# Reordering the engine programs of a fused retention and feed-forward block: feed-forward product ahead of the query rotation, first norm's transposes two chunks later

**Profiler page.** How to read it: one execution, slowest core, us unless ns; L and a number is a source line. 1 busy time by engine, 2 the same in 40 slices (tenths; PEclk the granted TensorE clock), 3 DMA queues, 4 the chain that set the end, 5 groups by cost and what they waited for, 6 DMA issues and landing times.

```text
span 898.4 us, 28973 instructions
## 1 busy us (share of the span) xinstructions
PE 777.6 (87%) x11533; PEld 628.3 (70%) x11533; DVE 628.2 (70%) x1286; ACT 608.1 (68%) x1858; POOL 572.1 (64%) x628
## 2 busy tenths in 40 slices
PE   4676899997989979799898979979798997979876
PEld 3565777786767867677676767757676776868655
DVE  6655578886885858677685966768588575858465
ACT  4334577875876858587586767858586775758864
POOL 3645677875775757577575766767577575757631
PEclk9878899999998999899998999999899999999987
DMA  9311111111211202111111211112121111112000
GB/s 327 81 25 34 28 38 38 38 41 36 55 37 37 52 20 61 36 38 46 48 44 25 63 36 32 50 30 56 33 57 38 34 40 24 45 37 53 25 9 28
DMA packets 66693, 42.12 MB, mean 47 GB/s; under 512 B 38264, under 2 KB 56192, under 8 KB 66560
## 3 DMA queue, kind: packets, MB, share of 16 engines
q1 hardware_dynamic: 65840, 39.48, 17.1%
q10 hardware_dynamic: 720, 0.80, 0.3%
HBM read 10.89 MB, written 4.20 MB: 17 GB/s over the span
## 4 chain that ended last, share of the span: by engine, by line
PE 65%; DVE 16%; ACT 9%; issue 6%; POOL 2%; DMA 1%; ACTq 0%; DVEq 0%; POOLq 0%
PE ring L289 34%; PE O_E L289 12%; PE outs L289 8%; PE ring L304 7%; ACT N L663 4%; DVE N L994 3%; DVE y_lo L1003 3%; DVE swapped L950 2%; PE O_O L289 2%; ACT normed L623 2%; DVE sin_k L967 2%; DVE rot_k L964 2%; POOL gn_rstd L1237 1%; ACT y_hi L682 1%; ACT h2T L698 1%
## 5 line engine op out<-in xcount | busy, mean ns | idle before, releaser
L1244 POOL TENSOR_TENSOR y<-y,gate 128x512 f32<-128x512 f32 x123 | 162.3, 1340 | 166.9 <-ACT y L676 166.8
L669 ACT ACTIVATE gate<-ring 128x512 f32<-128x512 f32 x128 | 76.1, 601 | 75.4 <-PE ring L289 67.1
L974 DVE TENSOR_TENSOR A<-ring,consts 128x256 f32<-128x256 f32 x128 | 48.2, 418 | 99.9 <-PE ring L289 99.5
L1237 POOL TENSOR_TENSOR gn_rstd<-gn_var,minus_half 128x8 f32<-128x8 f32 x64 | 105.4, 1647 | 5.0
L1221 POOL TENSOR_TENSOR qT<-qT,swapped 128x512 f32<-128x512 f32 x64 | 83.2, 1300 | 39.2 <-DVE swapped L950 39.2
L1003 DVE TENSOR_TENSOR y_lo<-y,y_hi 128x512 fp32r<-128x512 f32 x126 | 105.1, 873 | 1.1 <-ACT y_hi L682 1.1
L1227 POOL TENSOR_TENSOR rot_k<-rot_k,sin_k 128x256 f32<-128x256 f32 x128 | 100.6, 807 | 4.7 <-DVE sin_k L967 4.4
L289 PE MATMUL ring<-hT_hi,wg_hi 128*128 128x512 f32 x128 | 54.9, 429 | 54.6 <-DVE delta L1029 53.3
L945 DVE TENSOR_TENSOR turned<-ring,rotary_q 128x512 f32<-128x512 f32 x64 | 44.2, 690 | 81.3 <-PE ring L289 81.2
L988 DVE TENSOR_TENSOR S<-ring,S 128x512 f32<-128x512 f32 x112 | 77.2, 690 | 29.7 <-PE ring L289 27.6
L676 ACT ACTIVATE y<-ring,gn 128x512 f32<-128x512 f32 x126 | 91.9, 777 | 5.3 <-DVE y_lo L1003 4.1
(11 more groups left out here) (176 smaller groups left out, 2523.1 us busy)
## 6 DMA issues: line engine op xcount, KB each, us to landing
v<-v_odd SPq DMA_DIRECT2D x128, 128.0 KB, 2.3
k_odd<-rot_k SPq DMA_DIRECT2D x128, 64.0 KB, 2.1
X<-in_x SPq DMA_DIRECT2D x16, 256.0 KB, 4.1
out<-X SPq DMA_DIRECT2D x15, 256.0 KB, 2.6
key_tables<-in_const SPq DMA_DIRECT2D x7, 256.0 KB, 7.8
rotary_q<-in_const_q SPq DMA_DIRECT2D x2, 512.0 KB, 8.3
N<-in_w_qkT SPq DMA_DIRECT2D x1, 512.0 KB, 4.9
N<-in_w_vT SPq DMA_DIRECT2D x1, 512.0 KB, 6.6
```

The costliest lines, as they stand in the source:

```text
L669: e.activation(gate[:, n % 2, :], bank_of["gate", n][:, :], ACT.Silu).then_inc(sem["gate"])
L1237: e.tensor_tensor(gn_rstd[:, i % 2, :, :].rearrange("p e a -> p (e a)"), gn_var[:, i % 2, :, :].rearrange("p e a -> p (e a)"), minus_half[ ...
L1244: e.tensor_tensor(y[:, n % NY, :], y[:, n % NY, :], gate[:, n % 2, :], ALU.mult).then_inc(sem["y"])
```

**Starting point.**

| | us |
|---|---|
| median of 3 runs | 900.05 (898.12 to 904.43) |
| the profiled execution, its own time | 900.26 |
| its span in the profile | 898.4 |
| TensorE busy | 777.6 (87%) |
| VectorE busy | 628.2 (70%) |
| ScalarE busy | 608.1 (68%) |
| GpSimd busy | 572.1 (64%) |
| mean granted clock of TensorE | 0.943 of full speed |

**Task.**

```python
def attn(x):                                  # x: (8, 1024, 128)
    q, k = rotary(x @ Wq.T), rotary(x @ Wk.T) # 8 heads x 64
    v, g = x @ Wv.T, x @ Wg.T                 # 8 heads x 128
    scores = (q @ k.T) * D ** -0.5 * decay    # causal, gamma_h ** (t - s)
    o = scores @ v
    o = (o - mean(o)) * rsqrt(var(o) + EPS) * gn_weight + gn_bias
    return (o * silu(g)) @ Wo.T

def ffn(x):
    x_prev = shift_one_token(x)
    xr, xk = mu_r * x + (1 - mu_r) * x_prev, mu_k * x + (1 - mu_k) * x_prev
    return sigmoid(xr @ W_r.T) * (square(relu(xk @ W_k.T)) @ W_v.T)

sa, ca, ga, sb, cb, gb = split(silu(c) @ w_mod)   # |ga|, |gb| at least 0.25
x = x + ga * attn(layernorm(x) * (1 + ca) + sa)
x = x + gb * ffn(layernorm(x) * (1 + cb) + sb)
```

**Patch.** Only the order of stages in the engines' programs changes, and the step in which some are issued; the instructions are the same.

- VectorE: `ffn_product` of a group moves from the end of the step to ahead of `rotate_q`; `full_h` moves from `step + 8` to `step + 6` and also ahead of `rotate_q`; `residual` moves ahead of the later `norm_heads`; `mod_gates` and `split_w_k` move to the end of the loop body, `split_w_k` one step later.
- TensorE: the first norm's `transpose_n(g, 0)` moves from `step + 8` to `step + 6` (two chunks later) and from behind the projections to ahead of `project_out`.
- ScalarE: the first norm's apply moves ahead of `round_y`, its rounding from `step + 8` to `step + 7`. GpSimd: `low_h` from `step + 10` to `step + 9`.
- First chunks: `rotate_k` of chunks 3 to 6 comes ahead of the norms on VectorE and ahead of `rotate_q` on GpSimd, `EARLY` is 4 instead of 5, and `project_k` of chunks 0 and 1 comes at the end of TensorE's step.
- Last groups: the feed-forward stages of group `LAST - 2` get steps of their own, `mix_delta(LAST - 1)` comes one step earlier, `mix_shift(LAST - 1)` and `round_mix(LAST - 1)` stand elsewhere, and `project_ffn_k(LAST - 1)` is issued inside the loop.

```diff
--- before.py
+++ after.py
@@ -34,7 +34,7 @@
 PJ, PW = GC // PARTS, W // PARTS
 LAST_HEADS = 2 * NCHUNK - 2, 2 * NCHUNK - 1
 
-AHEAD, EARLY = 3, 5
+AHEAD, EARLY = 3, 4
 
 SEMAPHORES = (
     "A_E", "A_O", "attend", "cond", "const", "const_q0", "const_q1", "cos_k", "cos_q", "delta", "ffn_out",
@@ -530,6 +530,8 @@
 
             mod_columns()
             for step in steps:
+                for _ in due(step - 68, 1, 1):
+                    project_ffn_k(LAST - 1)
                 for i in due(step - 5, 1, NCHUNK):
                     turn_heads(i)
                 for i in due(step, 1, NCHUNK):
@@ -542,24 +544,30 @@
                     recall(i)
                 for i in due(step, 1, NCHUNK):
                     state(i)
-                for g in due(step - 14, GC, LAST - 1):
+                for g in due(step - 14, GC, LAST - 2):
                     project_r(g)
+                for _ in due(step - 65, 1, 1):
+                    project_r(LAST - 2)
+                for g in due(step + 6, GC, NGROUP, AHEAD):
+                    transpose_n(g, 0)
                 for i in due(step - 6, 1, NCHUNK - 1):
                     project_out(2 * i)
                 for i in due(step - 6, 1, NCHUNK - 1):
                     project_out(2 * i + 1)
-                for g in due(step - 14, GC, LAST - 1):
+                for g in due(step - 14, GC, LAST - 2):
                     project_ffn_k(g)
-                for g in due(step - 15, GC, LAST - 1):
+                for _ in due(step - 65, 1, 1):
+                    project_ffn_k(LAST - 2)
+                for g in due(step - 15, GC, LAST - 2):
                     project_ffn_out(g)
-                for g in due(step - 12, GC, LAST - 1):
+                for _ in due(step - 66, 1, 1):
+                    project_ffn_out(LAST - 2)
+                for g in due(step - 12, GC, LAST - 2):
                     transpose_n(g, 1)
                 for m in due(step + 4, 1, NCHUNK):
                     project_q(m)
-                for i in due(step + 2, 1, NCHUNK):
+                for i in due(step + 2, 1, NCHUNK, 2):
                     project_k(i)
-                for g in due(step + 8, GC, NGROUP, AHEAD):
-                    transpose_n(g, 0)
                 for g in due(step - 9, GC, LAST):
                     turn_out(g)
                 for i in due(step + 1, 1, NCHUNK):
@@ -572,11 +580,14 @@
                     mod_gates()
                 for g in due(step + 5, GC, AHEAD):
                     transpose_n(g, 0)
+                for _ in due(step - 63, 1, 1):
+                    transpose_n(LAST - 2, 1)
                 for _ in due(step - 66, 1, 1):
                     transpose_n(LAST - 1, 1)
                 for i in due(step + 1, 1, NCHUNK):
                     project_v(i, 0)
-            project_ffn_k(LAST - 1)
+                for i in due(step + 2, 1, 2):
+                    project_k(i)
             project_r(LAST - 1)
             last_turn_out()
             last_out(0)
@@ -793,30 +804,40 @@
                     norm_apply(g, 1)
                 for _ in due(step - 65, 1, 1):
                     norm_apply(LAST - 1, 1)
-                for g in due(step - 13, GC, LAST - 1):
+                for g in due(step - 13, GC, LAST - 2):
                     act_r(g)
+                for _ in due(step - 64, 1, 1):
+                    act_r(LAST - 2)
+                for g in due(step + 9, GC, NGROUP, AHEAD):
+                    norm_apply(g, 0)
                 for i in due(step - 4, 1, NCHUNK - 1):
                     round_y(2 * i)
                 for i in due(step - 4, 1, NCHUNK - 1):
                     round_y(2 * i + 1)
-                for g in due(step - 11, GC, LAST - 1):
+                for g in due(step - 11, GC, LAST - 2):
                     modulate2(g)
-                for g in due(step + 9, GC, NGROUP, AHEAD):
-                    norm_apply(g, 0)
-                for g in due(step + 8, GC, NGROUP, AHEAD):
+                for g in due(step + 7, GC, NGROUP, AHEAD):
                     round_h(g)
-                for g in due(step - 12, GC, LAST - 1):
+                for g in due(step - 12, GC, LAST - 2):
                     round_mix(g)
-                for g in due(step - 13, GC, LAST - 1):
+                for _ in due(step - 64, 1, 1):
+                    round_mix(LAST - 2)
+                for g in due(step - 13, GC, LAST - 2):
                     act_k(g)
+                for _ in due(step - 64, 1, 1):
+                    act_k(LAST - 2)
                 for i in due(step + 2, 1, NCHUNK):
                     copy_v(i, 1)
                 for _ in due(step, 1, 1):
                     round_w_k()
+                for _ in due(step - 66, 1, 1):
+                    round_mix(LAST - 1)
                 for i in due(step - 3, 1, NCHUNK):
                     gate_silu(2 * i)
                 for i in due(step - 3, 1, NCHUNK):
                     gate_silu(2 * i + 1)
+                for _ in due(step - 62, 1, 1):
+                    modulate2(LAST - 2)
                 for _ in due(step - 65, 1, 1):
                     modulate2(LAST - 1)
                 for i in due(step + 2, 1, NCHUNK):
@@ -831,8 +852,6 @@
                     scale_head(2 * i)
                 for i in due(step - 3, 1, NCHUNK - 1):
                     scale_head(2 * i + 1)
-                for _ in due(step - 67, 1, 1):
-                    round_mix(LAST - 1)
             act_k(LAST - 1)
             last_scale(0)
             last_scale(1)
@@ -1120,48 +1139,58 @@
                     norm_stats(g, 0)
                 for i in due(step, 1, NCHUNK):
                     add_state(i)
+                for i in due(step + 2, 1, EARLY + 3, 3):
+                    rotate_k(i)
                 for i in due(step - 1, 1, EARLY):
                     norm_heads(i, 0)
                 for i in due(step - 1, 1, EARLY):
                     norm_heads(i, 1)
+                for g in due(step + 6, GC, NGROUP, AHEAD):
+                    full_h(g)
+                for g in due(step - 15, GC, LAST - 2):
+                    ffn_product(g)
+                for _ in due(step - 66, 1, 1):
+                    ffn_product(LAST - 2)
+                for _ in due(step - 67, 1, 1):
+                    mix_shift(LAST - 1)
                 for m in due(step + 4, 1, NCHUNK):
                     rotate_q(m)
-                for g in due(step + 8, GC, NGROUP, AHEAD):
-                    full_h(g)
                 for i in due(step - 5, 1, NCHUNK - 1, NCHUNK - GC):
                     last_gate(2 * i + 1)
-                for _ in due(step - 1, 1, 1):
-                    mod_gates()
+                for _ in due(step - 65, 1, 1):
+                    split_mix(LAST - 2)
                 for _ in due(step + 4, 1, 1):
                     split_w("w_v", raw_vc, wv)
                 for g in due(step + 5, GC, AHEAD, 1):
                     full_h(g)
-                for i in due(step + 2, 1, NCHUNK):
+                for i in due(step + 2, 1, 3):
                     rotate_k(i)
+                for i in due(step + 2, 1, NCHUNK, EARLY + 3):
+                    rotate_k(i)
+                for g in due(step - 9, GC, LAST):
+                    residual(g)
                 for i in due(step - 1, 1, NCHUNK, EARLY):
                     norm_heads(i, 0)
                 for i in due(step - 1, 1, NCHUNK, EARLY):
                     norm_heads(i, 1)
-                for g in due(step - 9, GC, LAST):
-                    residual(g)
                 for _ in due(step - 65, 1, 1):
                     norm_stats(LAST - 1, 1)
                 for i in due(step - 5, 1, NCHUNK - 1):
                     low_y(2 * i)
                 for i in due(step - 5, 1, NCHUNK - 1):
                     low_y(2 * i + 1)
-                for g in due(step - 12, GC, LAST - 1):
+                for g in due(step - 12, GC, LAST - 2):
                     mix_shift(g)
-                for g in due(step - 13, GC, LAST - 1):
+                for _ in due(step - 64, 1, 1):
+                    mix_shift(LAST - 2)
+                for g in due(step - 13, GC, LAST - 2):
                     split_mix(g)
-                for g in due(step - 15, GC, LAST - 1):
-                    ffn_product(g)
-                for _ in due(step - 67, 1, 1):
-                    mix_shift(LAST - 1)
-                for _ in due(step - 1, 1, 1):
-                    split_w_k()
                 for _ in due(step - 67, 1, 1):
                     split_mix(LAST - 1)
+                for _ in due(step - 1, 1, 1):
+                    mod_gates()
+                for _ in due(step - 2, 1, 1):
+                    split_w_k()
             last_heads(0)
             last_heads(1)
             last_residual(0)
@@ -1278,11 +1307,15 @@
             at.wait_ge("small_consts", 2)
             norm_rstd(0, 0)
             for step in steps:
+                for i in due(step + 4, 1, EARLY + 3, 3):
+                    rotate_k(i)
```

(16 more changed lines are left out.)

**Outcome.** The kernel now needs 9.9% less time.

| | before | changed |
|---|---|---|
| median of the runs, us | 899.98 | 811.97 (810.48 to 813.04) |
| the profiled execution, its own time, us | 900.26 | 813.04 |
| its span in the profile, us | 898.4 | 811.2 |
| TensorE busy, us | 777.6 | 745.9 (92%) |
| mean granted clock | 0.943 | 0.977 |

The ratio of the times is 0.9014 (95% interval 0.8977 to 0.9052), 88 us less.

The account below looks back on a forecast made before the run. TensorE was taken to bound the steady part. From 900: 53 off for the stall, 6 back, 15 off for clock, 5 for residual, 2 for last groups, 5 back for new waits, giving 836 us, range 815 to 865.

Parts of the forecast that it names:

- Main cause of the measured gain: Steady part: TensorE's gate product waits for the bank VectorE's feed-forward product frees last; moving it takes off 53 us.
- What the stall would turn into: Steady part, after the move: TensorE next meets sin_k and the norms, 0 to 0.7 us a time, about 6 back.
- The clock: Slices behind the stalls: the stall lowers the clock, some 30 us over the kernel; half counted, 15 off.
- The first chunks: Start of the kernel: the sum holds no term for its new orders.
- Transposes and residual: Residual ahead of norms saves 5 us; moved transposes and rounding meeting a query rotation add about 5 of new waits.
- The last groups: End of the kernel: the shorter last groups save perhaps 2 us.
- The side on which it might have ended slower: Other three steps of a group: full_h and earlier residual each bring waits near 1.5 us; near 915; slower chance 0.03.

Follow-up runs that it names:

- the product half way: The kernel before with VectorE's feed-forward product placed between the key rotation and the head norms; 849.54 us, ratio 0.9413.

**Why the prediction was wrong in size.**

The forecast was 836 us with a range of 815 to 865; the kernel took 811.97, faster than the range allows. The direction, the main cause and its place were right; the sum was 24 us short.

**Main cause of the measured gain: right.** The forecast was that VectorE's feed-forward product, issued last in its step, held a PSUM bank that TensorE's gate product wanted, 53.3 us over 12 times, and that ahead of the query rotation it would fit into time in which VectorE idles. With this one move the kernel took 824.09 us instead of 901.04: 77 of the 88 us. Put back alone in the changed kernel, it took 882.29 us instead of 811.97. Of the 66 to 72 us that the forecast gave as the other engines' busy time between 300 and 400 us, the 72 was TensorE's own weight load; the other engines had 66 to 70.

**What the stall would turn into: wrong by its whole size.** The forecast put back 6 us for waits on the key rotation and the head norms that TensorE would meet next. There were none: with the product alone moved, TensorE's idle time in the eleven middle groups fell from 61.8 to 12.7 us, by 49.1, against 48.8 us that it had waited there for the product. The estimate had been 0 to 0.7 us a time, and its lower end is what happened. Nor was it foreseen that a late feed-forward key product in the last groups would wait 1.6 us instead of 5.1.

**The clock: right in mechanism, somewhat small in size.** The forecast read some 30 us of lower clock in the slices behind two stalls and counted half, 15, without a row for the halving. With the product alone moved the granted clock of the middle groups rose from 0.95 to 1.00, and TensorE's busy time for the same matmuls fell by 19.2 us there, so the half was nearer than the 30. One reason is that the slices also hold low clock that costs nothing: from 375.00 to 376.75 us TensorE still stood idle and the clock was already 0.61. That it is the length of the stall that brings the clock down was tried: with the product half way, stalls of 1.7 us in place of 4.4, the clock stayed at 1.00 and the kernel took 849.54 us. The Trainium skill, "TensorE: Matmul & The Clock Gate", section "HAM oscillation — how this bites in real kernels", describes a loop in which a wait in each round sends the array back to half rate, so that every round starts cold. The trace agrees: after each of the 12 stalls of 4.4 us the granted clock was 0.50, and a matmul of the gate or value products took 0.63 instead of 0.39 us.

**The first chunks: the step that failed, with a term of nothing.** The sum had no term for them; no row ahead of 300 us was read, though the change names them. The list of TensorE's waits had 9.6 us over 3 times for the key rotation, more than the 5.8 us that the forecast took from the same list for the residual, and the longest of them is 5.91 us at 48.86 us. Their new orders alone made the kernel 888.06 us instead of 901.04, 13 us: VectorE no longer holds the key rotation behind head norms that wait for GpSimd. In the stretch up to the first group's output TensorE's granted clock was 0.95 instead of 0.90 as well.

**Transposes and residual: taken as nothing together, worth about 10.** The forecast gave 5 us for the residual and took 5 for new waits where the moved transposes meet a query rotation. The product with the transposes took 817.08 us, 7 less than the product alone (ranges 816.99 to 819.88 and 821.41 to 825.93). In idle time this made 3.4 us more in the middle groups: some 4 us of new waits each for the head norm and the key rotation, against 5.0 us less for the residual. What the sum lacked is 7.1 us less busy time there: the transposes of the first norm no longer run at the pace at which ScalarE delivers their inputs (a median of 273 ns instead of 328). TensorE's list of waits had only 2.4 us over 10 times for that. The residual's move did not save the 5 us: TensorE's wait for it fell from 5.8 to 0.8 us when the transposes moved and the residual did not, and 4.7 us of waits for the head norm stood in its place. With the residual moved too a group took 46.33 us instead of 46.51.

**The last groups: wrong in sign.** They were counted as 2 us of gain and cost 10.9: with their schedule as it was before, the changed kernel took 801.08 us. A feed-forward key product now stands ahead of the last heads' transposes and output product and waits 6.16 us for its input, and two more waits in the last groups take 3.2 and 3.7 us. That this product's place is the larger part of the cost is argued from these rows and not tried by itself.

Put together, by the runs: 77 for the product, 13 for the first chunks, about 10 for transposes and residual (7 measured, 3 as the remainder), less 11 for the last groups, 89 us; the forecast had 62, 0, 0 and 2. The parts were measured in different kernels, so they need not add up exactly.

The side on which it might have ended slower, full_h and residual each bringing a new wait of 1.5 us in the other steps, did not show: the largest wait on VectorE that is left in the middle groups totals 4.7 us over 11 times, and none there is longer than 0.9 us. The 915 us given for that side had no sum beside it.

**What to carry to other kernels.**

Where the busiest engine takes buffers from a ring, look for the consumer that frees one last in its own program while it has idle time earlier in the same step: moving that one operation was worth 77 of 900 us here, and the lower clock behind the stalls was a quarter of what it gave back. When a change reorders start, middle and end of a pipeline, price each stretch from its own rows: here the start gave 14 us, the middle 75, and the end took 2; undoing the new schedule of the end made the kernel still 11 us faster. An operation fed in pieces by another engine can hide most of its wait in its busy time (here 2.4 us of listed waits against 7.1 us of busy time that went), so compare its mean duration with the same operation elsewhere.

**What the runs showed of the hardware.**

How long TensorE stood decided on its clock, not how often: 12 stalls of 1.7 us left the granted clock at 1.00, while all 12 stalls of 4.4 us brought it down to 0.50, in eight cases before the first matmul behind the stall and in four within the first four matmuls. Lengths between 1.7 and 4.4 us were not tried. In the eleven middle groups the lower clock cost 19.2 us of busy time, about 1.7 us a stall.
